# Message passing, node update and part of the shared layer merged into one stage of a graph network kernel

### What does this kernel compute?

```python
xn = layernorm(x)
h = xn @ W_lin + b_lin                       # graph attention
feat = (h @ W_gat).reshape(N, 8, 32)
el, er = (feat * attn_l).sum(-1), (feat * attn_r).sum(-1)
e = leaky_relu(el[src] + er[dst], 0.2)
e = exp(e - segment_max(e, dst)[dst])
a = e / segment_sum(e, dst)[dst]
out = segment_sum(feat[src] * a[:, :, None], dst).reshape(N, 256) + gat_bias
gat = h + leaky_relu(out, 0.01)
x = x + gat + mix(xn)                        # mix: linear attention over all nodes
y = layernorm(x)                             # feed-forward
shared = gelu(y @ W1s + b1s) @ W2s + b2s     # 256 -> 1024 -> 256
w = top2_normalised(softmax(y @ Wr))         # 2 of 8 experts for each node
routed = sum_e w[:, e] * (gelu(y @ W1p[e] + b1p[e]) @ W2p[e] + b2p[e])
x = x + shared + routed
```

### Which lines change?

`message` and `update` go, and one new stage, `flow`, takes their place and 28 of the 49 shared tiles as well. `timetable` runs an iteration per tile, 52 in all, and each kind of work of an iteration belongs to an earlier or later tile (`STAGES`: the lag, the first and the last tile). An iteration sums nine groups of one tile in three batches of three, updates the tile two behind, turns the tile three behind and, for the first 28 tiles, takes the shared layer of the tiles three and four behind. TensorE does this in three blocks: three groups, then four chunks of a layer. The features of a batch are gathered into one of three buffers, and the one-hot matrices and weighted rows of a batch are made with one instruction each. `scan` now ranks the tiles by their number of groups, and the groups, the stores and the slots go by that order; there are 441 groups. The linear terms of the update (`base_rows`) move into `scan`, where ScalarE stores them. The weights of all layers are loaded during `flow`; `experts` keeps 21 shared tiles and the 105 routed blocks.

```diff
+PER = 9
+BATCH = 3
+COLS_B = BATCH * GJ
+NG = PER * NT
+LATE = 21
+EARLY = NT - LATE
-NB = NT + NRB
+NB = LATE + NRB
...
 def scan(k):
...
         @block.scalar
         def _(act):
+            for t in range(NT):
+                b, rows = t % 2, LAST if t == NT - 1 else P
+                act.wait_ge(b_mm, t + 1)
+                if t + XB < NT:
+                    load_x_tile(t + XB)
+                if t > 1:
+                    act.wait_ge(b_st[b], 16 * (t // 2))
+                nc.scalar.activation(bst[:rows, b, :], pu[b][:rows, 0:D], ACT.Copy).then_inc(b_cp, 1)
+                act.wait_ge(b_cp, t + 1)
+                act.dma_start(k.base_d[t * P:t * P + rows, :], bst[:rows, b, :]).then_inc(b_st[b], 16)
...
         @block.tensor
         def _(pe):
+            def base_tiles(a, z):
+                for t in range(a, z):
+                    b, rows = t % 2, LAST if t == NT - 1 else P
+                    if t > 1:
+                        pe.wait_ge(b_cp, t - 1)
+                    for c in range(DK):
+                        nc.tensor.matmul(pu[b][:rows, 0:D], k.xnT[:, c, t * P:t * P + rows], k.w_lin[:, c, :], start=c == 0, stop=False)
+                    nc.tensor.matmul(pu[b][:rows, 0:D], k.ones[0:1, 0:rows], k.cb[0:1, :], start=False, stop=False)
+                    pe.wait_ge(x_ld[t % XB], 16 * (t // XB + 1))
+                    nc.tensor.matmul(pu[b][:rows, 0:D], k.ident[:rows, :rows], xs[:rows, t % XB, :], start=False, stop=True).then_inc(b_mm, 1)
...
+            base_tiles(4, 20)
             turn(0, k.ident)
+            base_tiles(20, 26)
             turn_back(0)
             turn(1, flip)
+            base_tiles(26, 34)
             turn_back(1)
...
+            base_tiles(34, NT)
             turn(2, k.ident)
             turn_back(2)
...
+STAGES = dict(sums=(0, 0, NT), next_records=(-1, 1, NT), last_sums=(1, 0, NT), base=(1, 0, NT), update=(2, 0, NT), update_late=(2, EARLY + 2, NT),
+              turn=(3, 0, NT), late=(3, EARLY, NT), up=(3, 0, EARLY), down=(4, 0, EARLY), result=(5, 0, EARLY), store=(6, 0, EARLY))
+ITERATIONS = NT + 3
...
+def flow(k):
...
+        @block.gpsimd
+        def _(pool):
+            def body(at, s):
+                p = at("sums")
+                if not p:
+                    return
+                for q in range(BATCH):
+                    if q == 0:
+                        pool.wait_ge(rec_in[p.b], 16 * PER * (p.i + 1))
+                        settle(pool, k.passed)
+                    pool.wait_ge(made, 3 * p.t + q + 1)
+                    settle(pool, k.passed)
+                    for n in range(COLS_B):
+                        c = n % GJ * R + H + 1
+                        pool.indirect_dma_start(feat[:, q, n, :], None, k.feat_d[:, :],
+                                                IndexOn(ap=rec[:, p.b, BATCH * q + n // GJ, c:c + 1].bitcast(I32), axis=0)).then_inc(feat_in[q], 16)
...
+        @block.scalar
+        def _(act):
+            load_weights(k, act, (X,))
+            def weights(p, q):
+                act.wait_ge(mm_done, 3 * (3 * p.t + q + 1))
+                nc.scalar.activation(wt[:, (p.b + q) % 2, :, D:GF], rec[:, p.b, BATCH * q:BATCH * (q + 1), :].rearrange(
+                    "p g (j r) -> p (g j) r", j=GJ)[:, :, 0:H], ACT.Copy).then_inc(ex_done, 1)
...
+            def body(at, s):
+                p = at("turn")
+                if p:
+                    act.wait_ge(tr_done, p.t + 1 + C2)
+                    act.wait_ge(lg_mm, p.t + 1)
+                    act.wait_ge(up, 2 * p.t + 2 if at("up") else CU + 2 * EARLY)
+                    nc.scalar.activation(x2t[:, p.b, :, 0:p.rows], pt[:, 0:DK * P].rearrange("p (k n) -> p k n", k=DK)[:, :, 0:p.rows],
+                                         ACT.Copy).then_inc(x2t_done, 1)
+                if at("sums"):
+                    weights(at("sums"), 1)
+                p = at("turn")
+                if p:
+                    act.wait_ge(lg_mm, p.t + 1 + C2)
+                    nc.scalar.activation(k.logits[:p.rows, ds(p.t, 1), :], pl[:p.rows, :].unsqueeze(1), ACT.Copy).then_inc(lg_done, 1)
+                p = at("update")
+                if p:
+                    act.wait_ge(mv_done, p.t + 1)
+                    nc.scalar.activation(sd[:p.rows, p.b, :], mv[:p.rows, p.b, 1:2], ACT.Sqrt, bias=k.eps[:p.rows, :]).then_inc(sd_done, 1)
+                if at("up"):
+                    gelu(at("up"), 0)
+                if at("sums"):
+                    weights(at("sums"), 2)
+                p = at("next_records")
+                if p:
+                    act.wait_ge(rec_in[p.b], 16 * PER * (p.i + 1))
+                    weights(p, 0)
+                if at("up"):
+                    gelu(at("up"), 1)
+                if isinstance(s, int) and s < len(LOADS):
+                    load_weights(k, act, LOADS[s])
...
+        @block.vector
+        def _(dve):
...
+            def weigh(p, q):
+                n, r = 3 * p.t + q, (p.b + q) % 2
+                dve.wait_ge(mm_done, 3 * (n + 1))
+                dve.tensor_tensor(oh[:, r, :, :], k.iota[:, :].unsqueeze(1).broadcast_to([P, COLS_B, P]),
+                                  rel[:, p.b, BATCH * q:BATCH * (q + 1), :].rearrange("p g j -> p (g j)").unsqueeze(2).broadcast_to([P, COLS_B, P]),
+                                  ALU.is_equal)
+                dve.wait_ge(feat_in[q], 16 * COLS_B * (p.t + 1))
+                dve.tensor_tensor(wt[:, r, :, 0:D].rearrange("p n (h c) -> p n h c", h=H),
+                                  feat[:, q, :, :].rearrange("p n (h c) -> p n h c", h=H),
+                                  rec[:, p.b, BATCH * q:BATCH * (q + 1), :].rearrange("p g (j r) -> p (g j) r", j=GJ)[:, :, 0:H].unsqueeze(3).broadcast_to([P, COLS_B, H, HD]),
+                                  ALU.mult).then_inc(made, 1)
...
+            def body(at, s):
+                sums, update = at("sums"), at("update")
+                if at("result"):
+                    result(at("result"))
+                if sums:
+                    in_tile(sums)
+                    weigh(sums, 0)
+                if at("last_sums"):
+                    add(at("last_sums"), 2)
+                if update:
+                    residual(update)
+                if sums:
+                    weigh(sums, 1)
+                    add(sums, 0)
+                if update:
+                    normalise(update, at("update_late"))
+                if sums:
+                    weigh(sums, 2)
+                    add(sums, 1)
...
+        @block.tensor
+        def _(pe):
...
+            def body(at, s):
+                for q in range(BATCH):
+                    if at("sums"):
+                        for u in range(BATCH * q, BATCH * (q + 1)):
+                            product(at("sums"), u)
+                    if q == 0 and at("turn"):
+                        turn(at("turn"))
+                    if at("down") and q < 2:
+                        for c in range(4 * q, 4 * q + 4):
+                            second_layer(at("down"), c)
+                    if q == 0 and at("turn"):
+                        router(at("turn"))
+                    if at("up") and q > 0:
+                        first_layer(at("up"), range(4 * q - 4, 4 * q))
...
 def experts(k):
...
-    SLOTS_AT, FIRST = NT // 2 - 6, NT // 2 - 1
+    SLOTS_AT, FIRST = LATE // 2 - 2, LATE // 2 - 1
...
-            act.wait_ge(sh_in, 64)
-            load_weights(k, act, range(X))
             act.wait_ge(tab_in, 16)
...
 def build(nc, ins, out):
...
-    message(k)
-    update(k)
     wide.close()
...
+    flow(k)
     route(k)
     experts(k)
```

More of the change, by code:

```diff
@@ L92, in each_tile, with pipeline @@
     yield NT - 1, 0, LAST, NT // 2
-def pipeline(eng, *stages):
+def pipeline(eng, *stages, tiles=NT):
     most = max(lag for lag, _ in stages)
@@ L102, in step @@
             at = (b - lag) % 2
-            if isinstance(s, int) and not 0 <= s - lag < NT:
+            if isinstance(s, int) and not 0 <= s - lag < tiles:
                 continue
-            rows = LAST if isinstance(s, int) and s - lag == NT - 1 else P
+            rows = LAST if isinstance(s, int) and s - lag == tiles - 1 else P
             stage(s - lag, at, rows, i + (b - lag - at) // 2)
@@ L110, in pipeline @@
         step(s, s % 2, s // 2)
-    with eng.Fori(head // 2, NT // 2) as i:
+    with eng.Fori(head // 2, tiles // 2) as i:
         for b in range(2):
             step(2 * i + b, b, i)
-    for s in range(NT - 1, NT + most):
+    for s in range(tiles - 1, tiles + most):
         step(s, s % 2, s // 2)
@@ L905, in _, with load_x_tile @@
         def _(act):
+            def load_x_tile(t):
+                rows = LAST if t == NT - 1 else P
+                act.dma_start(xs[:rows, t % XB, :], ins["x"][t * P:t * P + rows, :]).then_inc(x_ld[t % XB], 16)
+            for t in range(XB):
+                load_x_tile(t)
+            for t in range(NT):
[8 more added lines that the diff above has]
```

(107 more changed lines are left out.)

566 lines of the change are left out of this document (288 added, 278 removed).

### Where does the old version spend its time?

One profiled execution on the slowest core, in us unless ns is written; L12 is line 12 of the kernel. 1 busy time (PEld: TensorE's weight loads), 2 busy tenths in 40 slices (PEclk: granted clock), 3 DMA queues, 4 the chain that ended last, 5 costly groups with the idle time before them and its releaser, 6 DMA issues. The chain is left out here.

```text
span 3691.9 us, 62314 instructions
## 1 busy us (share of the span) xinstructions
PE 2720.0 (74%) x14188; PEld 1984.7 (54%) x14189; DVE 1686.9 (46%) x3641; ACT 723.7 (20%) x2323; POOL 2013.9 (55%) x2166
## 2 busy tenths in 40 slices
PE   4588799990016666666666667925999999999995
PEld 3357534440003333433333334625999999999995
DVE  4469656665865555565555545630111111111111
ACT  2213112210000000000000002302343333333331
POOL 1378777776427777777777773437000244444442
PEclk8899789995557667676666666957999999999998
DMA  4200000000023333333333365456111466666555
GB/s 153 59 3 2 3 3 3 3 3 16 36 75 105 103 106 103 105 105 104 105 105 103 105 92 86 128 115 94 56 54 54 129 183 184 176 180 185 181 176 158
DMA packets 265144, 344.89 MB, mean 93 GB/s; under 512 B 128527, under 2 KB 204911, under 8 KB 264189
## 3 DMA queue, kind: packets, MB, share of 16 engines
q0 software_dynamic: 82864, 152.14, 17.9%
q1 hardware_dynamic: 164460, 182.97, 16.7%
q10 hardware_dynamic: 17792, 9.47, 1.6%
HBM read 296.94 MB, written 53.86 MB: 95 GB/s over the span
## 5 line engine op out<-in xcount | busy, mean ns | idle before, releaser
L1166 PE MATMUL pSum<-group_weighted,group_onehot 128*128 128x264 f32 x1760 | 747.8, 577 | 508.9 <-DVE group_weighted L1137 508.9
L1101 POOL DMA_INDIRECT group_feat<-feat_rows,group_records x880 | 880.2, 1000 | 307.2 <-issue 251.0
L1166 PEld LDWEIGHTS pSum<-group_weighted,group_onehot 128*128 128x128 f32 x1760 | 445.4, 274 | 810.7 <-issue 733.1
L538 POOL DMA_INDIRECT gathered_el<-el_rows,gather_index x476 | 518.4, 1089 | 159.3 <-issue 136.5
L1701 PE MATMUL pY<-w_down,hiddenT 128*128 x2464 | 559.0, 380 | 39.1 <-ACT hiddenT L1658 39.1
L1701 PEld LDWEIGHTS pY<-w_down,hiddenT 128*128 128x128 f32 x2464 | 457.7, 191 | 95.5 <-issue 39.3
L1606 DVE TENSOR_TENSOR result_plus_bias<-pY,b_down_rows 128x256 f32<-128x256 f32 x154 | 65.4, 425 | 934.1 <-PE pY L1701 934.1
L1658 ACT ACTIVATE hiddenT<-pH,b_up 128x128 f32<-128x128 f32 x1232 | 349.1, 370 | 667.4 <-PE pH L1693 667.1
L1693 PE MATMUL pH<-tokensT,w_up_of_block 128*128 128x128 f32 x3360 | 392.4, 275 | 2.8 <-DMA w_up_of_block<-in_L_ffn_W1p 2.8
L1693 PEld LDWEIGHTS pH<-tokensT,w_up_of_block 128*128 128x128 f32 x3360 | 383.5, 192 | 3.1 <-issue 3.0
L1137 DVE TENSOR_TENSOR group_weighted<-group_feat,group_records 128x512 f32<-128x512 f32 x440 | 303.2, 689 | 160.0 <-DMA group_feat<-feat_rows,group_records 157.3
(11 more groups left out here) (344 smaller groups left out, 2919.1 us busy)
## 6 DMA issues: line engine op xcount, KB each, us to landing
w_up_of_block<-in_L_ffn_W1p SPq DMA_DIRECT2D x105, 1024.0 KB
group_feat<-feat_rows,group_records POOLq DMA_INDIRECT x880, 2.8
w_down<-in_L_ffn_W2p ACTq DMA_DIRECT2D x8, 1024.0 KB, 11.7
gathered_el<-el_rows,gather_index POOLq DMA_INDIRECT x476, 2.3
group_records<-edge_rows SPq DMA_DIRECT2D x440, 10.0 KB, 1.8
tokens<-x2n_rows SPq DMA_DIRECT2D x49, 128.0 KB, 2.1
out<-sum_rows POOLq DMA_DIRECT2D x5, 1248.0 KB, 13.5
xn<-in_x SPq DMA_DIRECT2D x4, 1536.0 KB
```

Source lines behind the costliest of these rows:

```text
L538: pool.indirect_dma_start(got[:, b, c, :], None, k.el_d[:, :], IndexOn(ap=idx[:, b, c:c + 1], axis=0)).then_inc(g_land[b], 16)
L1101: pool.indirect_dma_start(feat[:, u, j, :], None, k.feat_d[:, :], IndexOn(ap=rec[:, u, at:at + 1].bitcast(I32), axis=0)).then_inc(feat_in[ ...
L1166: last = nc.tensor.matmul(ps[u][:, 0:GF], oh[:, u, j, :], wt[:, u, j, :], start=j == 0, stop=j == GJ - 1)
```

### What were the times without the change?

| what | value |
|---|---|
| median of three runs (3685.59 to 3722.87) | 3688.35 us |
| the profiled execution: its own time, its span | 3693.65 us, 3691.9 us |
| busy: TensorE matmul, VectorE, ScalarE, GpSimd | 2720.0, 1686.9, 723.7, 2013.9 us |
| scan ends, message begins (read to 25 us) | 1075 us |
| message ends, update begins | about 2255 us |
| update ends, route begins | about 2415 us |
| experts begins, its dense TensorE work begins | about 2445 us, about 2540 us |
| first routed block | about 2905 us |

### What was expected?

GpSimd's gathers were taken to pace the message summing, with other work put into TensorE's gaps. The terms were 3688 - 160 - 208 - 85 + 70 + 20 = 3325 us, range 3240 to 3440.

### Faster or slower?

Faster: a run takes 7.9% less time than it did.

The kernel after takes 3411.99 us, the median of four runs (3385.13 to 3424.21); the kernel before took 3693.22 us in the runs beside it. That is 281 us faster. The ratio worked out from all runs is 0.9215, with a 95% interval of 0.9139 to 0.9291 (the two medians alone make 0.9239). The profiled execution took 3408.32 us, and its span is 3406.6 us. One run of experiment 4, and the only one of it with a trace, took 3553.3 us at a lower granted clock (0.797 over the run, against 0.858 to 0.866 in the other four) and is left out of its time.

A forecast was written before the change was run, and what follows sets the result against it.

The forecast's parts named there:

- The update as a pass of its own, 160 us taken off: The separate update pass, about 2255 to 2415 us in the kernel before, was to go: 160 us less.
- 28 shared tiles at 7.4 us taken out of the experts' stage, 208 us off: Experts' stage: 28 shared tiles of 52 records, 7.4 us each, were to leave it: 208 us less.
- TensorE's standstill before the experts' dense work, 85 us taken off: Start of the experts' stage: earlier weight loads were to remove most of 95 us before dense work: 85 us less.
- 70 us added for a fuller new stage: New stage: 1 us of engines' mutual waits for each of 49 tiles, plus 20 us filling and emptying: 70 us more.
- 20 us added for the scan: Scan: base tiles fall on an idle TensorE, but VectorE, its limit, gets the ranking: 20 us more.
- The way in which it could have ended slower: New stage: clock stays at 0.50, TensorE needs about 36 us a tile, 590 us more, 3845 in all; slower: 0.03.

The follow-up runs named there:

- experiment 4: Against the kernel after, ScalarE copies the multiplication's weights into PSUM, where VectorE reads them; 3367.83 to 3393.18 us in four runs, ratio to before 0.9163.

### Why was the prediction right, and where it missed?

The prediction was 3325 us with a range of 3240 to 3440, and faster by over 1% with 0.94. The measured 3412 us lies in the range, 87 us above the point. The mechanism was right: the gathers of GpSimd pace the summing of messages, so that work moved under them costs nothing, and whole passes behind them go. The main cause of the measured 281 us is that shift. With 26 of the 28 shared tiles put back into the experts' stage the kernel took 3585.42 us, 173 us more, and the merged stage kept its length (1283 against 1279 us). With the routed layers' weights loaded in the experts' stage again it took 3461.71 us, 50 us more. With a third of the gathers left out, and all other work kept, the merged stage fell from 1279 to 981 us: the gathers set its length. By the starts in the two traces, 254 of the 285 us between the profiled executions went from the experts' stage, 202 of them with the 28 shared tiles and 52 with the standstill at its start. The other 31 us are what is left of the update's 148 us after 90 us of longer gathers, 22 us of a later start and 5 us elsewhere. Point by point:

- **The update as a pass of its own, 160 us taken off: right.** From the last gather to the last normalised tile it was 173 us before and is 25 us after, 148 us less. No run put the update back by itself, so this rests on the two traces.
- **28 shared tiles at 7.4 us taken out of the experts' stage, 208 us off: right.** 26 tiles put back cost 188 us in the experts' stage, 7.2 us each, so 28 are 202 us.
- **TensorE's standstill before the experts' dense work, 85 us taken off: too large.** Moving the loads of the routed layers' weights back, and nothing else, cost 59 us in that stretch and 50 us in all. I had counted nearly the whole 95 us from the stage's start, and part of it, reading the first rows and turning them, is still there: TensorE waits 38.7 us for the first rows, and its dense work begins some 20 us after the first slot write.
- **70 us added for a fuller new stage: too small, and for the wrong reason.** I took 24 us for the gathers of a tile and added 1 us because TensorE, VectorE and ScalarE would wait for one another. A tile did take 25 us, but that was luck: GpSimd waited for none of them. My 24 us were the average over all gathers, with the waits ahead of the first one and of the padding (the last groups, which hold no edges); gathers of real edges came 1.307 us apart before, 23.5 us for 18 of them, and come 1.39 us apart now. From the first gather to the last normalised tile the stage takes 1279 us where the messages before (1175 us, read to 25) and my 70 make 1245. The gathers alone run for 90 us longer than before, because VectorE now weights six columns in one instruction of 1.76 us that reads two SBUF tensors, where it had one of 0.69 us for two, and a gather that starts meanwhile is held until it ends. That is 61 of the 90 us. Another 24 are holds at the one-hot instruction, which now reads two tensors in place of one, and some 6 are holds at the update's instructions, which were not beside gathers before. The cost of the multiplication was shown by moving one operand of it into PSUM: with two shared tiles in the stage the kernel went from 3585.42 to 3500.56 us, and the gathers from 1.405 to 1.299 us apart; this takes off the holds as well that the kernel before had at its multiplication, 38 us. With 28 shared tiles the same step, which costs ScalarE a copy and a wait, gave some 30 us, which is not clear of noise.
- **20 us added for the scan: right in size by luck, wrong in place.** The first gather starts 22.5 us later, and 5 us of that was there when the scan's first VectorE instruction began. I had put it on VectorE's ranking. The trace shows VectorE waiting for TensorE, which has base tiles (the matmuls of the update's linear terms) ahead of the small products that VectorE needs (below); until 3 us into the longest of these waits TensorE itself stood still for 6.9 us, for a load of x. Three such waits are 28.7 us, against at most 1.2 us for any product in the scan before. The scan before had a wait of 11.9 us for a load instead, which is why the sum is no more. With two shared tiles in the new stage and the same scan, the three waits were 10.6 us and the first gather started at 1084.9 us, so the size of this term changes from run to run by nearly as much as the term.
- **The way in which it could have ended slower, a clock of 0.50 and 36 us of TensorE for a tile (against 23, so not quite the doubling that I called it), did not come.** The clock granted with the shared tiles between the groups is 0.91, a mixture nearer to the upper level of 2.4 GHz, against 0.70 with the messages alone; TensorE is busy 17.9 of 25 us.

The waits of VectorE for TensorE in the scan of the kernel after, from 876 to 1100 us (who waited for whom: total in us, times, longest):

```profile
DVE carry_reversed L1077 <- PE pC L1143: 12.6, 1, 12.6
DVE position_values L1008 <- PE pOrder L1131: 8.9, 1, 8.9
DVE carry L1072 <- PE pC L1143: 7.2, 1, 7.2
```

The error of 87 us is thus mostly two terms: the merged stage 34 us longer than summed and the gain from the standstill some 30 us smaller. The rest are small ones of the same sign: 6 us of the shared tiles, 3 of the routing and 3 of the later start among them, and 9 us by which the two medians differ from the two profiled executions.

### What carries over to other kernels?

Where one engine issues without a pause, its work for one step is the price of the step, and other engines' work can be moved under it until theirs is as long; here 25 us of gathers carried a shared tile of 7.2 us for nothing, and with fewer gathers the same work took 20 us. Before merging small instructions of VectorE into long ones beside GpSimd's gathers, look at whether both inputs lie in SBUF. A gather that started meanwhile waited for the end, and over the stage the holds came to 130 us beside the long instructions, against 41 beside the short ones. With one operand of the multiplication in PSUM none was held. That was worth 85 us with two shared tiles in the stage, and some 30 us, not clear of noise, with 28, whose activations are also the work of ScalarE, which makes the copy; why it was less is not shown.

### What did the runs show of the hardware that I had not expected?

- An indirect DMA of GpSimd that starts during VectorE's multiplication of two SBUF tensors ends 0.82 to 0.83 us after that instruction, in 72 of 72 cases. One that is already under way is not lengthened, and the same multiplication with one input in PSUM holds none (95 cases).
- The same matmul work is cheaper when other matmuls fill the gaps between: message records took 517 ns on average over the stage with 28 shared tiles, at a granted clock of 0.91 between 1700 and 1725 us, where shared tiles stand between them. With two shared tiles in the stage they took 581 ns, at 0.66 in the same 25 us, which then hold none, and in the kernel before 577 ns, at 0.70 between 1125 and 1150 us. The Trainium skill ("Trainium Architecture — The Big Picture", section "What this means for kernel authors") says that "PE runs at 1.2 or 2.4 GHz depending on recent activity"; the traces agree: 0.66 and 0.70 without shared tiles between the messages, 0.91 with them.
